# Splitting the expert weights: six experts in the feed-forward stage on GpSimd, two in the adapted layer

### What is the reference?

```python
# x: 64 x 64 x 512 float32
x = x + ffn0(cond0(x))            # cond0: a 64x64 matrix per batch; ffn0: spline weights, 512 -> 2048 -> 512
z = x @ W.T + adapters(x)         # 8 low-rank adapters, one per batch
# L1 ffn: 8 experts, each token goes to its best 2
router_logits = z @ gate_w.T
top_w, sel = jax.lax.top_k(router_logits, 2)
top_w = jax.nn.softmax(top_w, axis=-1)
g = einsum('nd,efd->enf', z, gate_proj)   # F = 352
u = einsum('nd,efd->enf', z, up_proj)
eo = einsum('enf,edf->end', silu(g) * u, down_proj)
out = x + einsum('end,ne->nd', eo, tw)
```

### What was edited?

Each expert's weights are now one row of 4352 columns per partition (gate, up, down). Experts 2 to 7 are cut into 16 flat tiles of 1632 columns, each in three pieces of 544, without regard to the borders of gate, up and down. Each feed-forward tile loads one, ScalarE makes the high parts and GpSimd all low parts (steps 3, 4 and 7; before: steps 3 to 7); VectorE makes none. Experts 0 and 1 are loaded raw into the third slot after the feed-forward, and each of the 8 tiles of the adapted layer splits one piece of 544 columns of each of them, on ScalarE and VectorE, straight into slots 0 and 1. Expert 2 is loaded into the third slot when those pieces are done; the wait for it now stands in the expert stage. In step 2 of the feed-forward GpSimd issues the gather of the next conditions before `in_lo` instead of behind it.

```diff
-GH, GL, UH, UL = (i * DK * FD for i in range(4))
-DH_, DL_ = 4 * DK * FD, 4 * DK * FD + FC * D
-EW = 4 * DK * FD + 2 * FC * D
+GATE_AT, UP_AT, DOWN_W = 0, DK * FD, 2 * DK * FD
+HALF_W = 2 * DK * FD + FC * D
+EW = 2 * HALF_W
+
+
+EARLY = 2
+PIECE = HALF_W // LNT
+TILE_W = (NE - EARLY) * HALF_W // NT
+PARTS = TILE_W // PIECE
+assert PIECE * LNT == HALF_W and TILE_W * NT == (NE - EARLY) * HALF_W and PARTS * PIECE == TILE_W
...
-    gate_up_dram = dram("gate_up_dram", [2 * NE, P, 2 * DK * FD])
-    expert_down_dram = dram("expert_down_dram", [2 * NE, P, 2 * FC * D // 2])
+    late_dram = [dram(f"late_dram{l}", [P, NT, TILE_W]) for l in range(2)]
...
         def load_expert(sp, e, wait):
 
             slot = slots[:, e % SLOTS, :].bitcast(F32)
-            down = slot[:, DH_:].rearrange("p (l f a d) -> p l f a d", l=2, f=FC, a=2)
-            sp.dma_start(slot[:, GH:UH], gate_up_dram[e]).then_inc(weights_loaded, 16)
-            if wait:
-                sp.wait_ge(weights_loaded, LOADS * e + 16)
-            sp.dma_start(slot[:, UH:DH_], gate_up_dram[NE + e]).then_inc(weights_loaded, 16)
-            if wait:
-                sp.wait_ge(weights_loaded, LOADS * e + 32)
-            for a in range(2):
-                sp.dma_start(down[:, :, :, a, :], expert_down_dram[2 * e + a].rearrange("p (l f d) -> p l f d", l=2, f=FC)).then_inc(weights_loaded, 16)
-            if wait:
-                sp.wait_ge(weights_loaded, LOADS * (e + 1))
-
+            for l in range(2):
+                flat = late_dram[l].rearrange("p t w -> p (t w)")
+                for h in range(2):
+                    at = l * HALF_W + h * HALF_W // 2
+                    sp.dma_start(slot[:, at:at + HALF_W // 2], flat[:, (e - EARLY) * HALF_W + h * HALF_W // 2:][:, 0:HALF_W // 2]).then_inc(weights_loaded, 16)
+                    if wait:
+                        sp.wait_ge(weights_loaded, LOADS * e + 16 * (2 * l + h + 1))
+
+
+        early_raw = slots[:, SLOTS - 1, :].bitcast(F32).rearrange("p (e w) -> p e w", e=EARLY)
+        early_loaded = sem("early_loaded")
+
+        def load_early(sp):
+
+            for e in range(EARLY):
+                sp.dma_start(early_raw[:, e, :], io["early_w"][e]).then_inc(early_loaded, 16)
...
                 sp.wait_ge(split_stored, 32 * NT)
+                load_early(sp)
...
-        raw_gu, raw_down = sb("raw_gu", [P, DK, FD]), sb("raw_down", [P, FC, D // 2])
-        split_gu = sb("split_gu", [P, 2, DK, FD], F32R)
-        split_down = sb("split_down", [P, 2, FC, D // 2], F32R)
+        raw_part, split_part = sb("raw_part", [P, TILE_W]), sb("split_part", [P, 2, TILE_W], F32R)
...
-        PARTS = FC + DK
...
-        PART_AT = {3: [0], 4: [1], 5: [2, 3], 6: [4, 5], 7: [6]}
+        PART_AT = {3: [0], 4: [1], 7: [2]}
...
                 def load_part(t):
-                    sp.dma_start(raw_gu[:, :, :].rearrange("p k f -> p (k f)"), io["expert_gu"][bass.ds(t, 1)].rearrange("a p w -> p (a w)")).then_inc(raw_loaded, 16)
-                    sp.dma_start(raw_down[:, :, :].rearrange("p f d -> p (f d)"), io["expert_down"][bass.ds(t, 1)].rearrange("a p w -> p (a w)")).then_inc(raw_loaded, 16)
+                    sp.dma_start(raw_part[:, :], io["late_w"][bass.ds(t, 1)].rearrange("a p w -> p (a w)")).then_inc(raw_loaded, 16)
 
                 def store_part(t):
 
                     sp.wait_ge(split_low, PARTS * (t + 1))
-                    sp.dma_start(gate_up_dram[bass.ds(t, 1)].rearrange("a p w -> p (a w)"),
-                                 split_gu[:, :, :, :].rearrange("p l k f -> p (l k f)").bitcast(F32)).then_inc(split_stored, 16)
-                    sp.dma_start(expert_down_dram[bass.ds(t, 1)].rearrange("a p w -> p (a w)"),
-                                 split_down[:, :, :, :].rearrange("p l f d -> p (l f d)").bitcast(F32)).then_inc(split_stored, 16)
+                    for l in range(2):
+                        sp.dma_start(late_dram[l][:, bass.ds(t, 1), :].rearrange("p a w -> p (a w)"), split_part[:, l, :].bitcast(F32)).then_inc(split_stored, 16)
...
                 def low_part(t, i):
                     pool.wait_ge(split_high, PARTS * t + i + 1)
-                    nc.gpsimd.tensor_tensor(split_down[:, 1, i, :], raw_down[:, i, :], split_down[:, 0, i, :].bitcast(F32), ALU.subtract).then_inc(split_low, 1)
+                    cols = slice(i * PIECE, (i + 1) * PIECE)
+                    nc.gpsimd.tensor_tensor(split_part[:, 1, cols], raw_part[:, cols], split_part[:, 0, cols].bitcast(F32), ALU.subtract).then_inc(split_low, 1)
 
                 def body(t):
                     for v in range(PAIRS):
                             if has(t, dt):
                                 low_feature(t + dt, 2 * i)
                                 low_feature(t + dt, 2 * i + 1)
-                        if has_own(t):
-                            low_inner(t, v)
                         if has_next(t) and v == 2:
                             pool.wait_ge(pair_done, t + 2)
                             alone()
                             gather_cond(t + 2)
                         if has_own(t):
+                            low_inner(t, v)
                             for i in PART_AT.get(v, []):
-                                if i < FC:
-                                    low_part(t, i)
+                                low_part(t, i)
...
                 def part(t, i):
                     if i == 0:
-                        act.wait_ge(raw_loaded, 32 * (t + 1))
+                        act.wait_ge(raw_loaded, 16 * (t + 1))
                         if not is_int(t, 0):
 
                             act.wait_ge(split_stored, 32 * t)
-                    to, raw = (split_down[:, 0, i, :], raw_down[:, i, :]) if i < FC else (split_gu[:, 0, i - FC, :], raw_gu[:, i - FC, :])
-                    nc.scalar.activation(to, raw, ACT.Copy).then_inc(split_high, 1)
+                    cols = slice(i * PIECE, (i + 1) * PIECE)
+                    nc.scalar.activation(split_part[:, 0, cols], raw_part[:, cols], ACT.Copy).then_inc(split_high, 1)
...
-                def part(t, i):
-                    dve.wait_ge(split_high, PARTS * t + i + 1)
-                    nc.vector.tensor_tensor(split_gu[:, 1, i - FC, :], raw_gu[:, i - FC, :], split_gu[:, 0, i - FC, :].bitcast(F32),
-                                            ALU.subtract).then_inc(split_low, 1)
...
-                        if has_own(t):
-                            for i in PART_AT.get(v, []):
-                                if i >= FC:
-                                    part(t, i)
...
+        def early_piece(t, e):
+
+            at = lambda l: slots[:, e, bass.ds(l * HALF_W + PIECE * t, PIECE)]
+            return at(0), at(1), early_raw[:, e, bass.ds(PIECE * t, PIECE)]
...
-                    if first:
-                        if b:
-                            sp.wait_ge(weights_loaded, LOADS * b)
-                        load_expert(sp, b, False)
-
                 store_out(0)
                 next_x1(1)
                 steps(sp, body)
-                sp.wait_ge(weights_loaded, LOADS * (SLOTS - 1))
-                load_expert(sp, SLOTS - 1, False)
-                sp.wait_ge(weights_loaded, LOADS * SLOTS)
+                sp.wait_ge(weights_loaded, LOADS * EARLY)
+                load_expert(sp, EARLY, False)
...
+                    act.wait_ge(early_loaded, 16 * EARLY)
+                    for e in range(EARLY):
+                        to, _, raw = early_piece(t, e)
+                        nc.scalar.activation(to, raw, ACT.Copy).then_inc(early_high, 1)
...
+                        if s == 1:
+                            for e in range(EARLY):
+                                hi, lo, raw = early_piece(t, e)
+                                dve.wait_ge(early_high, EARLY * t + e + 1)
+                                ins = nc.vector.tensor_tensor(lo, raw, hi.bitcast(F32), ALU.subtract)
+                                if not has_next:
+                                    ins.then_inc(weights_loaded, LOADS)
...
+                sp.wait_ge(weights_loaded, LOADS * SLOTS)
...
-    gu = np.concatenate([gate, up]).transpose(0, 2, 1).reshape(2 * NE, DK, P, FD).transpose(0, 2, 1, 3).reshape(2 * NE, P, DK * FD)
     rows = np.zeros((NE, FP, D), np.float32)
     rows[:, 0:FD] = down.transpose(0, 2, 1)[:, :, columns]
+    flat = lambda w, n: w.reshape(NE, n, P, -1).transpose(0, 2, 1, 3).reshape(NE, P, -1)
+    experts_w = np.concatenate([flat(gate.transpose(0, 2, 1), DK), flat(up.transpose(0, 2, 1), DK), flat(rows, FC)], 2)
...
-        "expert_gu": gu,
-        "expert_down": rows.reshape(NE, FC, P, 2, D // 2).transpose(0, 3, 2, 1, 4).reshape(2 * NE, P, FC * D // 2),
+        "early_w": experts_w[0:EARLY],
+        "late_w": experts_w[EARLY:].transpose(1, 0, 2).reshape(P, NT, TILE_W).transpose(1, 0, 2),
```

(23 more changed lines are left out.)

### What did one profiled run look like?

How to read it: one execution, slowest core, us unless ns; L and a number is a source line. 1 busy time by engine, 2 the same in 40 slices (tenths; PEclk the granted TensorE clock), 3 DMA queues, 4 the chain that set the end, 5 groups by cost and what they waited for, 6 DMA issues and landing times. The chain is left out here.

```text
span 1288.3 us, 35115 instructions
## 1 busy us (share of the span) xinstructions
PE 1136.6 (88%) x12488; PEld 1053.2 (82%) x12489; DVE 717.9 (56%) x1211; ACT 507.3 (39%) x1042; POOL 717.0 (56%) x1081
## 2 busy tenths in 40 slices
PE   2588999998989899888989946999999999999995
PEld 1578888888888888777989945999999999899994
DVE  8759878889897888643434441333333333333332
ACT  2356655666665666434424311222222222222221
POOL 4677766777676777510524342555455555555553
PEclk9779888999898989777989977999999999999998
DMA  6134544555544555334964641465747484744443
GB/s 247 54 104 173 193 149 171 188 208 198 194 171 171 175 177 180 138 137 146 330 201 158 209 127 41 81 158 128 218 79 207 81 220 78 207 81 81 73 77 62
DMA packets 79329, 195.53 MB, mean 152 GB/s; under 512 B 13008, under 2 KB 34392, under 8 KB 74944
## 3 DMA queue, kind: packets, MB, share of 16 engines
q1 hardware_dynamic: 54144, 145.48, 32.9%
q0 software_dynamic: 19200, 38.94, 16.3%
q10 hardware_dynamic: 5952, 10.65, 2.5%
HBM read 114.76 MB, written 80.29 MB: 151 GB/s over the span
## 5 line engine op out<-in xcount | busy, mean ns | idle before, releaser
L895 POOL TENSOR_TENSOR in_lo<-inner,in_hi 128x512 fp32r<-128x512 f32 x128 | 178.9, 1398 | 89.9 <-ACT in_hi L1048 89.2
L1635 POOL TENSOR_TENSOR idle<-small 128x1 f32<-128x1 f32 x284 | 93.0, 330 | 198.2 <-DMA out<-result,scatter_at 125.8
L1713 PE MATMUL banks<-slots,zt_hi 128*128 x568 | 191.1, 336 | 5.6 <-DVE zt_lo L1802 3.0
L1715 PE MATMUL banks<-slots,zt_lo 128*128 x568 | 184.0, 324 | 0.0
L1714 PE MATMUL banks<-slots,zt_hi 128*128 x568 | 183.4, 323 | 0.0
L1814 DVE TENSOR_TENSOR hid<-silu_g,banks 128x352 f32<-128x352 f32 x71 | 37.0, 522 | 210.1 <-PE banks L1715 210.1
L1658 POOL DMA_INDIRECT out<-result,scatter_at x71 | 113.7, 1602 | 26.9 <-issue 23.3
L1048 ACT ACTIVATE in_hi<-inner 128x512 fp32r<-128x512 f32 x128 | 81.0, 633 | 120.2 <-DVE inner L1141 115.5
L967 PE MATMUL banks<-f_hi,gu_hi 64*128 64x256 f32 x512 | 91.6, 344 | 40.6 <-DVE inner L1141 38.9
L889 POOL TENSOR_TENSOR f_lo<-f_sum,f_hi 128x256 fp32r<-128x256 f32 x128 | 101.9, 815 | 39.2 <-ACT f_hi L1039 38.3
L1165 DVE TENSOR_TENSOR split_gu<-raw_gu,split_gu 128x352 fp32r<-128x352 f32 x64 | 106.0, 1675 | 22.7 <-ACT split_gu L1068 22.7
(11 more groups left out here) (228 smaller groups left out, 3496.7 us busy)
## 6 DMA issues: line engine op xcount, KB each, us to landing
gate_up_dram<-split_gu SPq DMA_DIRECT2D x16, 1408.0 KB, 5.2
slots<-gate_up_dram SPq DMA_DIRECT2D x16, 1408.0 KB, 7.1
expert_down_dram<-split_down SPq DMA_DIRECT2D x16, 768.0 KB, 7.1
slots<-expert_down_dram SPq DMA_DIRECT2D x16, 768.0 KB, 8.0
raw_gu<-in_expert_gu SPq DMA_DIRECT2D x16, 704.0 KB, 8.3
x_t<-in_x_t SPq DMA_DIRECT2D x16, 512.0 KB, 3.5
x_both<-in_x_tok SPq DMA_DIRECT2D x16, 512.0 KB, 5.9
x_both<-in_x_res SPq DMA_DIRECT2D x16, 512.0 KB, 3.4
```

Source lines behind the costliest of these rows:

```text
L895: nc.gpsimd.tensor_tensor(in_lo[:, cs, :], inner[u % 2][:, :, :], in_hi[:, cs, :].bitcast(F32), ALU.subtract).then_inc(in_done, 1)
L1635: nc.gpsimd.tensor_tensor(idle[:, at:at + 1], small[:, 0:1], small[:, 0:1], ALU.add)
L1713: nc.tensor.matmul(psum[bank][:, 0:FD], zt_hi[:, k, :], w_high, start=(k == 0), stop=False)
L1715: ins = nc.tensor.matmul(psum[bank][:, 0:FD], zt_lo[:, k, :], w_high, start=False, stop=(k == DK - 1))
```

### How fast was the old version?

| | before |
|---|---|
| time, median of 3 runs (lowest to highest) | 1276.18 us (1272.48 to 1278.65) |
| profiled execution, its own time | 1290.01 us |
| span of the profile | 1288.3 us |
| TensorE matmul busy | 1136.6 us (88%) |
| VectorE busy | 717.9 us (56%) |
| ScalarE busy | 507.3 us (39%) |
| GpSimd busy | 717.0 us (56%) |
| moved by DMA | 195.53 MB, mean 152 GB/s |
| granted TensorE clock, mean | 0.932 |

### What was expected?

The prediction had TensorE carry the feed-forward stage's time, its only large wait being for VectorE's product. From 1276 us it took 23 us there and 3 us in the adapted layer: 1250 us, range 1234 to 1266.

### Did it help?

| | before | after |
|---|---|---|
| time, median (lowest to highest) | 1277.41 us (1272.48 to 1290.33, 4 runs) | 1222.24 us (1217.09 to 1224.29, 4 runs) |
| span of the profile | 1288.3 us | 1222.6 us |
| from the start to the first store of an x1 tile | 113.94 us | 111.73 us |
| from there to the 16th store (the feed-forward stage) | 452.8 us | 387.7 us |
| from there to the load of the table's columns (adapted layer) | 207.4 us | 200.5 us |

The account below looks back on a forecast made before the run.

Parts of the forecast that it names:

- VectorE's lost load: Feed-forward stage: all 64 subtractions of gate and up weights, 1744 ns each, leave VectorE, about 100 us of its time.
- The size of the term: Feed-forward stage: 60% of TensorE's 39 us of waits for VectorE's product of silu and up is won, 23 us.
- TensorE's named waits for VectorE: Feed-forward stage: TensorE's only large wait, for the product of silu and up, 35.3 us in 420 us, about 39 us over 16 tiles.
- 2.3 us more per tile, 85% busy, with room: Feed-forward stage: three pieces of 544 columns, about 1.48 us each, raise GpSimd from some 75% to about 85% busy.
- 3 us forecast: Adapted layer: 3 us won from TensorE's 11.6 us of waits for x1 tiles, as two loads of split weights go.
- three for x1 tiles: Adapted layer: of 11.6 us of waits for x1 tiles, one gets longer by a few microseconds and the others go.
- The wait for the table's columns: Adapted layer: this 21.5 us wait should stay; expert 2's load moves in front but is issued well before.
- Works as before: Expert stage: works as before, with no gain or loss counted in the sum.

### Why was the prediction wrong?

The direction was right, the size was not: 1250 us (1234 to 1266) was forecast and 1222 us measured, a gain of 55 us where 26 were expected. The main cause of the gain is one instruction per tile: VectorE's subtraction at step 5 of the feed-forward stage, which took 3.9 us beside an unbroken run of GpSimd where the shortest of its kind took 0.51. It made the product of silu and up late and TensorE stand for about 1.76 us in each tile, and in about half of the tiles the clock then fell to 1.2 GHz. The change removes that hold twice over: it takes the subtraction off VectorE, and by issuing GpSimd's gather ahead of in_lo, at a time when GpSimd would have waited for in_lo's input anyway, it takes away the backlog that made GpSimd's run so long.

- **The cause.** The prediction gave the gain to VectorE's lost load: 64 subtractions at a mean of 1744 ns. That was the right instruction, but the mean hid that one in four took 3.9 us, and most of the loss hangs on that one. With the kernel before and nothing but the gather issued ahead of in_lo, all subtractions still on VectorE, the kernel took 1220.65 us, a tile 26.4 instead of 29.2 us, and the longest subtraction 1.59 us; with the subtractions left out and the gather where it was, 1226.5 us; with the whole change but the gather put back, 1228.4 us. Any one of them is enough. With the gather late but GpSimd's own three parts moved away from steps 3 to 5, 1245.4 us: the run of GpSimd is what counts, not the gather as such. The prediction did not weigh the swap of gather and in_lo at all.
- **The size of the term, first step that failed.** The prediction took the loss from TensorE's named waits for VectorE, 39 us over the stage, and counted 60% of them, 23 us, as won. Leaving out the subtractions alone brought 56 us (1282.65 to 1226.48), so even the whole 39 would have been too little. The named waits did fall by 24 us (35.3 to 11.2, in windows of 420 and 400 us), as forecast. But a tile at full clock got 3.1 us shorter (29.2 to 26.1): TensorE's time without a matmul fell from 3.04 to 0.71 us, and the matmuls' own busy time from 26.18 to 25.42 us, which no row of waits counts (the profile models the ends of matmuls, so that split is rough). Over 13 tiles that is 40 us.
- **The clock, second step that failed.** It had no term. In the profiled execution 6 of 13 tiles of the kernel before ran in part at 1.2 GHz and took 30.0 to 34.0 us instead of 29.2, in sum 17.7 us; that execution was 13 us slower than the median, so the clock's part of the 55 us is smaller than that. In the tile looked at, the clock fell right behind the stand for the late product, one of the waits that the prediction did count.
- **GpSimd.** Forecast: 2.3 us more per tile, 85% busy, with room. Measured: 1.0 us more (22.4 to 23.4; the pieces took 1.36 us each where 1.48 was forecast), 90% of a shorter tile, and TensorE did not wait for it. That came right partly by luck: with the same kind of low parts on GpSimd at steps 3 to 7 and the gather late, a 128-column subtraction of VectorE took 4.0 us and the kernel 1270 us. With them at steps 3, 4 and 7, as the change has them, it took 1236.5 us; the prediction did not look at the steps.
- **The adapted layer.** 3 us forecast, 6.9 us measured between the two profiled executions (207.4 to 200.5 us). That pair overstates it: the six profiled kernels with the old splitting took 200.6 to 207.7 us there, 204.1 in the mean, and the ten with two experts split in that layer 197.8 to 201.6, 199.7 in the mean. So about 4 us, and the forecast was good. The waits went as forecast: three for x1 tiles, 11.6 us in sum, became one of 6.1 us. The wait for the table's columns stayed (21.5 to 23.3 us).
- **The expert stage.** "Works as before" was wrong: it got longer, by 8.5 us between the two profiled executions and by about 6 in the mean of all kernels (513.7 us in six with the old layout, 520.1 in nine with the new). In the changed kernel's layout smaller rows take this away: with rows of 8.7 KB the stage took 522.7 us and the slowest gather 8.3 us to land, with rows of 4.4 KB 510.3 and 6.0 us (kernel 1213 us), with rows of 2.2 KB 508.2 and 5.0 us (1211.7 us). Large rows alone are not the reason, though: the kernel before loaded gate and up in rows of 11.3 KB (1408 KB over 128 partitions) and only down in rows of 1 KB, and its slowest gather took 5.7 us. Its large rows lay behind one another in memory, those of the change some 104 KB apart; that distance was not changed by itself, and its part stays open.

What stays open besides: why VectorE is let in between two GpSimd instructions in one case (1.3 us for the subtraction) and not in the other (3.9 us over four of them). The runs show that the long ones stand where GpSimd is behind with its work; they don't show the rule. And unneeded work of about the same length in the place of the long subtraction, with the gather late again, brought back about two thirds of the difference (1265.5 us), not all of it.

### What carries over to other kernels?

Look at the longest single instance of an instruction, not at its mean, and at what the other engine did during it: here a VectorE instruction with two on-chip inputs took up to 4 us beside GpSimd's unbroken run, and the order of GpSimd's work some steps earlier (a gather issued behind instead of ahead of a wait) decided how long that run was. A stand of TensorE in every tile costs itself and, where it was 1.5 to 1.8 us here, in about half of the tiles or more 0.8 to 4.8 us again in lower clock. Before crediting a change of several parts, run each part alone and each part undone: here undoing the swap cost 6 us, and doing it alone brought 59 (1279.9 to 1220.7 us).

### What was not expected of the hardware?

- A VectorE subtraction of 128 columns took 4021 ns in the mean beside a busy GpSimd, and 276 ns to 588 ns in kernels whose GpSimd left a gap there. It goes the other way too: GpSimd's in_lo took 1.93 us instead of 1.28 beside VectorE's feat_lo, another subtraction.
- VectorE's sums over one on-chip operand took 0.50 to 0.52 us each, all of them, beside the same busy GpSimd.
- TensorE's clock, in the 13 tiles of the feed-forward stage: in kernels whose longest stand per tile was 1.4 us or less it did not fall; with stands of 1.5 us in every tile it fell in 6 tiles, with 1.76 us in 6, with 1.63 us in 12, and in 11 in the kernel whose tiles had stands of up to 2.0 us. Once fallen it stayed at 0.51 of full speed for 13.6 us in the tile looked at, with TensorE busy all the time.
- With loads in rows of 8.7 KB, 104 KB apart, on one queue, the slowest gather of 2 KB rows on another landed after 8.3 us, with rows of 2.2 KB after 5.0; the median was 3.8 in both. The Trainium skill ("DMA: Bandwidth & Descriptors", "Queues, rings and completion order") has the DMA engines take turns between queues by whole packets. It does not speak of the size of the rows; that a small row waits the longer, the larger the rows of the other queue are, is a reading that the runs with smaller rows fit and the 11.3 KB rows of the kernel before do not.
